# Values ahead of the maxima's transposes, and the second score product in two halves

## The edit

`key_scores` gets an argument and does one of its two halves (pairs of heads) for each call. In part 0, `values` stands between the halves. In parts 1 and 2, `values(p)` stands ahead of `maxima_T(p)`, where `inputs_T(p + 1)` and `k_projection(p + 1)` stood, and these two stand between the halves. In part 3, `expert_products(1)` stands between the halves and `values` stays where it was. The order on ACT and two waits on PE follow.

```diff
@@ ACT's program
             centre_experts()
+            take_values(0)
             exp(0)
-            take_values(0)
             take_expert_products(0)
             for p in range(1, PARTS):
                 if p < LAST:
+                    take_values(p)
+                take_topT(p)
+                if p < LAST:
                     take_xnT(p + 1)
                     take_keys(p + 1)
-                take_topT(p)
                 if p == LAST:
                     take_expert_products(1)
                     tangent(0)
                 exp(p)
-                take_values(p)
+                if p == LAST:
+                    take_values(p)
                 take_x1T(p - 1)
@@ inputs_T
                 if p >= 2:
-                    pe.wait_ge(v_taken, 4 * (p - 1))
+                    pe.wait_ge(v_taken, 4 * p)
@@ values
                 else:
-                    pe.wait_ge(xnT_taken, p + 2)
+                    pe.wait_ge(xnT_taken, max(p + 1, 2))
@@ key_scores
-            def key_scores(p):
-
-                for a in range(GROUP_PAIRS):
-                    for b in range(PART_B):
+            def key_scores(p, a):
+
+                for b in range(PART_B):
...
@@ PE's program
             maxima_T(0)
-            key_scores(0)
+            key_scores(0, 0)
+            values(0)
+            key_scores(0, 1)
             less_maxima(0)
             q_projection(1)
-            values(0)
             expert_products(0)
             query_scores(1)
             for p in range(1, PARTS):
                 times_v(p - 1)
                 if p < LAST:
+                    values(p)
+                else:
+                    first_deviations(0)
+                    logits(0)
+                maxima_T(p)
+                key_scores(p, 0)
+                if p < LAST:
                     inputs_T(p + 1)
                     k_projection(p + 1)
                 else:
-                    first_deviations(0)
-                    logits(0)
                     expert_products(1)
-                maxima_T(p)
-                key_scores(p)
+                key_scores(p, 1)
                 less_maxima(p)
                 if p < LAST:
                     q_projection(p + 1)
                 attention_out(p - 1)
                 if p == LAST:
                     spread_gates(0)
-                values(p)
+                    values(p)
                 x1_T(p - 1)
                 if p < LAST:
                     query_scores(p + 1)
```

More of the change, by code:

```diff
@@ L749, in maxima_T @@
                 last.then_inc(topT_filled, 1)
-            def key_scores(p):
-                for a in range(GROUP_PAIRS):
-                    for b in range(PART_B):
[L755 to L760, removed]
+            def key_scores(p, a):
+                for b in range(PART_B):
+                    for j2 in range(2):
+                        for g in range(GROUPS):
+                            rows_of = slice(GROUP_ROWS * g, GROUP_ROWS * g + GROUP_ROWS)
+                            col = 512 * g + PART_TOK * a + SEQ * b
+                            mm(ps_s[SEQ * j2:SEQ * j2 + SEQ, col:col + SEQ], km[p % 2][rows_of, b, 2 * a + j2, :],
+                               qT[p % 2][rows_of, SEQ * b:SEQ * b + SEQ], start=a == 0 and b == 0, stop=False)
             def less_maxima(p):
```

## The program it belongs to

```python
def block(x, ctx, g_xattn, g_ffn, ...):      # x, ctx: 128 batches x 64 tokens x 128, all fp32
    q = heads(layernorm(x) @ Wq + bq); k = heads(ctx @ Wk + bk); v = heads(ctx @ Wv + bv)   # 16 heads of 8
    attn = softmax(q @ k.T / sqrt(8))        # per batch and head, 64 x 64
    x = x + tanh(g_xattn) * ((attn @ v) @ Wo + bo)
    h = layernorm(x)
    gates = softmax(top_2(h[:, 0] @ Wr.T))   # 8 experts, one choice for each batch
    x = x + tanh(g_ffn) * (h + sum_e gates[e] * (h @ A[e].T) @ Bw[e].T)
    return x
```

## Baseline

| what | value |
| --- | --- |
| time, median of 3 runs | 71.86 us (71.61 to 71.96) |
| the profiled execution | its own time 71.06 us, span of the slowest core 69.3 us |
| granted PE clock, all cores | 0.994 to 1.000 |
| busy share of the span | PE 82%, weight loads 58%, DVE 61%, ACT 38%, POOL 32% |
| chain that ended last | PE 72%, issue 11%, DVE 6%, ACT 6% |
| records on PE | 1391 matmuls, 1391 weight loads (an fp32 product has two of each, a transpose one) |
| DMA queue q8, kind instruction | 11 packets, 0.18 MB |
| `exp`, L398 on ACT | 8 instructions of 1021 ns, 11.6 us idle before them, on L770 |
| `key_scores`, L759 on PE | 512 records, 6.8 us busy, 1.7 us idle before them, "issue" |
| `less_maxima`, L770 on PE | 128 records, 5.6 us busy, 2.5 us idle before them, "issue" |

### Profiler output for the unedited kernel

How to read it: one execution, slowest core, us unless ns; L and a number is a source line. 1 busy time by engine, 2 the same in 40 slices (tenths; PEclk the granted TensorE clock), 3 DMA queues, 4 the chain that set the end, 5 groups by cost and what they waited for, 6 DMA issues and landing times.

```text
span 69.3 us, 3160 instructions; the slowest of 8 cores (67.5 to 69.3 us)
## 1 busy us (share of the span) xinstructions
PE 56.5 (82%) x1391; PEld 40.2 (58%) x1391; DVE 42.2 (61%) x127; ACT 26.3 (38%) x62; POOL 21.9 (32%) x47
## 2 busy tenths in 40 slices
PE   3999999992999969999985999939947789959510
PEld 1363448661668657768753758727735778839400
DVE  1489249970478997849990749991615974130450
ACT  3542254570791502950601960230970053513000
POOL 5877960000059998076000050000050004170000
PEclk9999999999999999999999999999999999999997
DMA  0958970000000000000000000000000000012022
GB/s 2 213 111 143 297 273 24 0 9 0 0 9 0 9 0 14 0 9 0 9 0 0 5 9 0 9 0 9 0 9 0 0 0 0 9 63 88 0 72 79
DMA packets 2319, 2.56 MB, mean 37 GB/s; under 512 B 257, under 2 KB 2050, under 8 KB 2306
## 3 DMA queue, kind: packets, MB, share of 16 engines
q1 hardware_dynamic: 2162, 2.23, 11.4%
q10 hardware_dynamic: 144, 0.13, 1.1%
HBM read 1.84 MB, written 0.52 MB: 34 GB/s over the span
## 4 chain that ended last, share of the span: by engine, by line
PE 72%; issue 11%; DVE 6%; ACT 6%; DVEq 0%; ACTq 0%
PE ps_s L759 9%; PE ps_s L770 7%; PE ps_s L739 7%; PE ps_o L796 5%; PE ps_x L668 5%; PE ps_o L790 4%; PE ps_s L867 4%; PE ps_y L703 4%; ACT wT L398 3%; PE ps_s L668 3%; PE ps_z L691 3%; PE ps_y L835 3%; PE ps_z L748 2%; PE ps_x L682 2%; PE ps_x L714 2%
## 5 line engine op out<-in xcount | busy, mean ns | idle before, releaser
L398 ACT ACTIVATE wT<-ps_s 128x1024 f32<-128x1024 f32 x8 | 7.8, 1021 | 11.6 <-PE ps_s L770 11.6
L528 DVE TENSOR_REDUCE s_top<-ps_s 128x8 f32<-128x512 f32 x16 | 9.9, 682 | 3.4 <-PE ps_s L739 3.4
L288 POOL TENSOR_TENSOR rstd<-var_eps,minus_half 128x2 f32<-128x2 f32 x4 | 2.8, 700 | 25.2 <-DVE var_eps L487 25.2
L759 PE MATMUL ps_s<-qT,km 32*64 32x64 f32 x512 | 6.8, 231 | 1.7 <-issue 1.7
L770 PE MATMUL ps_s<-topT,spread 32*64 32x256 f32 x128 | 5.6, 389 | 2.5 <-issue 2.5
L759 PEld LDWEIGHTS ps_s<-qT,km 32*64 32x64 f32 x512 | 6.0, 130 | 2.6 <-issue 2.6
L273 POOL TENSOR_TENSOR rstd<-var_eps,minus_half 128x2 f32<-128x2 f32 x4 | 3.0, 747 | 10.6 <-DVE var_eps L487 10.6
L520 DVE TENSOR_SCALAR qT<-ps_z,qk_bias 128x256 f32<-128x256 f32 x4 | 1.9, 483 | 6.9 <-PE ps_z L691 6.9
L796 PEld LDWEIGHTS ps_o<-wT,vb 128*32 128x32 f32 x256 | 4.9, 110 | 1.4
L278 POOL TENSOR_SCALAR xn<-xt,mean_var,rstd 128x128 f32<-128x128 f32 x6 | 5.2, 873 | 0.4 <-POOL rstd L273 0.2
L796 PE MATMUL ps_o<-wT,vb 128*32 128x64 f32 x256 | 5.2, 219 | 0.0
(11 more groups left out here) (137 smaller groups left out, 107.0 us busy)
## 6 DMA issues: line engine op xcount, KB each, us to landing
xt<-x_dram SPq DMA_DIRECT2D x4, 128.0 KB, 4.3
cT<-ctxT_dram SPq DMA_DIRECT2D x4, 128.0 KB, 5.4
out_dram<-res SPq DMA_DIRECT2D x4, 128.0 KB, 1.8
a_in<-a_dram SPq DMA_DIRECT2D x1, 256.0 KB, 5.1
bwT<-bwT_dram SPq DMA_DIRECT2D x1, 256.0 KB, 5.5
w_rest<-w_rest_dram SPq DMA_DIRECT2D x1, 132.5 KB, 5.2
w_qk<-w_qk_dram ACTq DMA_DIRECT2D x1, 129.0 KB, 3.1
rows<-rows_dram SPq DMA_DIRECT2D x1, 0.5 KB
```

Of the source, the lines that this page charges most:

```text
L398: nc.scalar.activation(wT[p % 2][:, :, a, :], ps_s[:].rearrange("p (g a q) -> p g a q", a=GROUP_PAIRS, q=PART_TOK)[:, :, a, :], ACT.Exp, s ...
L528: nc.vector.tensor_reduce(s_top[p % 2][:, :, g, 0:GROUP_HEADS], s_bank(g).rearrange("p (t j k) -> p t j k", t=PART_TILES, k=SEQ), AX_X, AL ...
L759: mm(ps_s[SEQ * j2:SEQ * j2 + SEQ, col:col + SEQ], km[p % 2][rows_of, b, 2 * a + j2, :], qT[p % 2][rows_of, SEQ * b:SEQ * b + SEQ], start= ...
```

## Expected

PE was taken to bound the kernel in the four parts, cut by two waits and four gaps of issue. Terms 0.15 + 0.8 + 0 - 0.2 gave 0.75 us later: 72.5 us, range 71.6 to 73.2.

## On the chip

Change in run time: +2.0%.

| | before | after |
| --- | --- | --- |
| time, median | 71.79 us | 73.15 us (72.61 to 73.47) |
| ratio | | 1.0205, 95% interval 1.015 to 1.026 |
| profiled execution, span of the slowest core | 71.06, 69.3 us | 73.32, 71.5 us |
| span, mean of the eight cores | 68.4 us | 70.1 us |
| PE, DVE, ACT busy | 82%, 61%, 38% | 78%, 59%, 37% |

A forecast was written before the change was run, and what follows sets the result against it.

The forecast's parts named there:

- The pauses are PE running out of code at every 126th record: Second scores and subtraction of the maxima: four gaps of issue, 4.19 us in all, stand multiples of about 126 records apart.
- Inputs and keys ahead of the row maxima cost nothing, nor do values there: Parts 1 and 2: values (0.61 us) replace inputs and keys (0.80 us) where row maxima bound anyway; little is gained.
- 0.7 us for each of parts 1 and 2 without pauses: Parts 1 and 2: 0.80 us now stands between the maxima's transposes and the exponential; without gaps, 0.7 us later each.
- Part 0: 0.15 us later: Part 0: gap shrinks from 1.46 to about 0.85 us, but the subtraction falls wholly behind it; 0.15 us later.
- Part 1: its pause stays, 0.8 us later: Part 1: gap stays at 0.6 to 0.7 us for 0.56, the boundary falling before the keys' move; 0.8 us later.
- Part 2: the added work lies ahead of the boundary and is absorbed, nothing more: Part 2: added work runs ahead of the code boundary and is absorbed; 0 us added.
- Part 3: 0.2 us earlier: Part 3: expert products move behind the maxima's transposes, a 1.14 us gap falls to about 0.5; 0.2 us back.
- The strongest way to a faster kernel: 1.5 us of the pauses vanishes: Work between the halves gives reload time in parts 1 and 2 too; 1.5 of 4.19 us vanishes, time 71.1 us.

## Afterwards

### Why the change costs 1.4 us and the prediction had 0.7

The main cause: the change puts 3.23 us of PE's work (values 0.62 in part 0, transposes and keys 0.80 in each of parts 1 and 2, expert products 1.01 in part 3) between the maxima's transposes and the exponential. In that stretch PE waits for no other engine, so work put into it counts in full. It takes work away from two stretches that another engine bounds anyway: DVE's row maxima (2.5 us) ahead, ACT's exponentials (1.95 us) behind. The transposes start only 0.55 us sooner for it, summed over the parts (means over the cores), and from the end of the subtraction to the next first scores it is 2.1 to 2.2 us with the change as without. Against the cost stand PE's pauses for code, times in which it waits for its next instructions to be loaded: in that stretch they shrink.

How much the order costs by itself shows where PE doesn't pause. From the start of the maxima's transposes to the end of the subtraction, medians over the cores in us:

| part | old order | new order | work moved in | where neither pauses |
| --- | --- | --- | --- | --- |
| 0 | 2.92 | 3.69 | 0.62 | both orders with 28 more matmul records ahead |
| 1 | 2.92 | 3.89 | 0.80 | old: only part 0 changed; new: the changed kernel |
| 3 | 2.91 | 4.09 | 1.01 | both orders with 28 more matmul records ahead |

Each part costs its moved work and 0.15 to 0.17 us more. In part 1 that is the cut of the second scores in two: they take 1.63 us (0.85 and 0.78) on core 1 and not 1.47. With part 2, which pauses in every kernel here, put at part 1's 0.97 us, the four come to 3.9 us. Less the 0.55 us by which the transposes start sooner that would be 3.3 us; 1.6 us was measured from the first scores of part 0 to PE's end, and 1.4 us in the time. The rest is what the pauses gave back. Beyond the lengths of the table they cost 4.7 us before and 2.9 after, worked out by subtraction; the idle time that the profile shows for them, 3.5 and 2.2 us, is less.

With 28 more matmul records ahead of all work the pauses stand elsewhere in both orders. The old order then took 53.6 us from the first scores of part 0 to PE's end and the new one 56.9: 3.3 us, where at the original place of the code it was 1.6. Neither is free of pauses there: the old order has them in part 2's second scores and behind part 3's subtraction, the new one in part 1's subtraction and part 2. So the order makes the kernel slower, and at the original place the shrinking pauses hid about half of what it costs.

Point by point:

- "The pauses are PE running out of code at every 126th record": this held. A boundary below is the record at which the next block of instructions is needed. On core 1 PE resumed after 215, 467, 847 and 1099 matmul records before the change, and after 720, 847 and 1226 with 28 records put ahead of the same work. The pauses left part 0 altogether, and one came into the product of part 1's weights and values, which had had none. The Trainium skill, "Runtime: NRT & Kernel Launch", Instruction fetch mechanics, says that instructions are refilled in blocks of 256 while the current one runs, and that crossing a boundary is mostly hidden. The spacing agrees (2782 records over 11 loads, 253 each); of the 11 loads on core 1 only four end a pause, but these pauses were not small: 3.5 us on the mean core before.
- "Inputs and keys ahead of the row maxima cost nothing, nor do values there": this held but for about 0.1 us. From the first scores to the transposes it is 3.76 to 3.96 us in parts 1 and 2 (means over the cores) either way, and putting the values alone back behind the subtraction left part 1 at 9.76 us for 9.77.
- "0.7 us for each of parts 1 and 2 without pauses": the size was short, 0.97 us in part 1.
- "Part 0: 0.15 us later": 0.41 us. I had taken the pause of one core, 1.46 us, the longest of the eight; the median was 1.13, and it fell by 0.28 us only.
- "Part 1: its pause stays, 0.8 us later": 0.43 us, as the pause went. It depends on what part 0 does: with part 0 in the old order it stayed, and part 1 took 1.5 us more. This miss made the sum look better than its terms were.
- "Part 2: the added work lies ahead of the boundary and is absorbed, nothing more": this is the step that failed. Part 2 took 0.63 us more. On the mean core PE resumed 3.92 us after the maxima's transposes began, 0.27 later than before, so the pause didn't absorb the added work whole, and 30 records of the subtraction stood behind the pause for 14 before, 1.19 us for 0.76 on core 1. The values' 16 records ahead had moved the boundary: with them put back the subtraction was cut in its middle and part 2 took 10.78 us, not 11.13, in the profiled execution. Over all executions the mean span of the cores fell by 0.1 us only.
- "Part 3: 0.2 us earlier": 0.17 us later. The pause fell as I said, from 1.14 to 0.59 us (medians), but 1.01 us of expert products stood in the path and the transposes began only 0.36 us sooner.
- "The strongest way to a faster kernel: 1.5 us of the pauses vanishes": that much nearly did vanish (1.3 us as idle time, about 1.75 by the subtraction above), and the kernel was slower all the same, as the order costs more than that.

The forecast's sum of 0.75 us stands against 0.41, 0.43, 0.63 and 0.17 us. In parts 0 and 2 the pauses absorbed less of the moved work than forecast; in part 3 the expert products cost more than the smaller pause and the earlier transposes gave back.

My own first account after the result fell as well. It priced each part by itself, and held that parts 1 and 2 changed alone cost the same with the values moved as without; they took 73.67 and 72.26 us. What rule starts a load I haven't settled. From the record 126 before a pause to PE's resuming the medians are 3.4 to 4.0 us in all kernels, single ones 2.6 to 7.8, and the load before PE's resuming started 0.3 to 5.2 us after that record.

### What to carry to other kernels

Before moving work, name for each stretch what ends it: work taken from under another engine's bound gives nothing back, and put into a stretch that bounds the others it costs its whole time. In this kernel the pauses of "issue" at a constant spacing of instructions were code loads, and their place was not a property of the work there; where such pauses show, they should be read on all cores, and an order of work should be compared at two or more offsets of the code before it is called better or worse. Here the offset alone was worth 2% (70.27 for 71.58 us), as much as the change.

### What the runs showed of the hardware that was not expected

A pause for code can be moved with instructions that do nothing. In the old order 28 short records ahead took the pauses of parts 0 and 1 away and moved those of parts 2 and 3, and the kernel became 1.3 us faster though its scores began 0.9 us later (9.7 for 8.8 us, medians of the cores). A load of 16 KB took 0.9 to 1.5 us in all kernels here, and where PE paused it went on 2.2 to 2.9 us after the load's start, 1.2 to 1.6 us after its end.
